# Two image buffers for the signs, x pieces loaded without round trips, and a last stage in place

**Profiler page.** One profiled execution on the slowest core, in us unless ns is written; L12 is line 12 of the kernel. 1 busy time (PEld: TensorE's weight loads), 2 busy tenths in 40 slices (PEclk: granted clock), 3 DMA queues, 4 the chain that ended last, 5 costly groups with the idle time before them and its releaser, 6 DMA issues. The chain is left out here.

```text
span 1356.1 us, 34077 instructions
## 1 busy us (share of the span) xinstructions
PE 1187.9 (88%) x12850; PEld 935.9 (69%) x12850; DVE 1026.2 (76%) x1771; ACT 889.0 (66%) x1574; POOL 433.0 (32%) x476
## 2 busy tenths in 40 slices
PE   0899979999999999999999999888899997999800
PEld 0555568999999999999999999644455554555500
DVE  6777458999999999999999999277566733163494
ACT  0677887888888888888888886104414255666292
POOL 6200044466565556556556553100000010000010
PEclk9999989999999999999999999878989998999955
DMA  9988853553454454544444441387775230000079
GB/s 329 419 275 334 339 189 93 131 145 97 135 141 102 135 138 109 131 134 112 131 133 113 136 126 53 146 342 249 239 251 196 70 123 0 1 0 0 0 313 401
DMA packets 146920, 220.73 MB, mean 163 GB/s; under 512 B 115000, under 2 KB 116196, under 8 KB 142176
## 3 DMA queue, kind: packets, MB, share of 16 engines
q1 hardware_dynamic: 135696, 151.97, 37.2%
q0 software_dynamic: 6480, 47.19, 9.2%
q10 hardware_dynamic: 4608, 19.67, 3.7%
HBM read 131.58 MB, written 86.93 MB: 161 GB/s over the span
## 5 line engine op out<-in xcount | busy, mean ns | idle before, releaser
L1771 PE MATMUL b_conv_bank<-b_sign,wsign 128*128 (+1 forms) x1728 | 296.4, 328 | 10.5 <-ACT b_sign L1550 7.7
L1771 PEld LDWEIGHTS b_conv_bank<-b_sign,wsign 128*128 128x128 bf16 x1728 | 168.5, 98 | 141.5 <-issue 29.5
L824 POOL TENSOR_TENSOR b_vacc<-b_vacc 128x576 f32<-128x576 f32 x128 | 180.2, 1408 | 193.9 <-ACT b_vacc L919 193.1
L1060 PE MATMUL b_bank<-b_tkh,x_first 96*96 96x100 f16 x1536 | 220.5, 210 | 2.4 <-DVE b_tml L1041 2.4
L1062 PE MATMUL b_bank<-b_tkh,x_first 96*96 96x100 f16 x1536 | 220.2, 209 | 0.0
L1061 PE MATMUL b_bank<-b_tkl,x_first 96*96 96x100 f16 x1536 | 220.2, 209 | 0.0
L1060 PE MATMUL b_bank<-x_first,b_tmh 96*96 96x200 f16 x768 | 194.4, 253 | 15.4 <-DVE b_yl L1025 10.1
L1018 DVE SCALAR_TENSOR_TENSOR b_value_sum<-b_vin,value_taps,b_value_sum 128x576 f32<-128x576 f32 x256 | 206.3, 806 | 0.0
L1060 PEld LDWEIGHTS b_bank<-b_tkh,x_first 96*96 96x96 f16 x1536 | 192.8, 126 | 3.9 <-DVE b_tml L1041 2.7
L1062 PEld LDWEIGHTS b_bank<-b_tkh,x_first 96*96 96x96 f16 x1536 | 192.9, 126 | 0.0
L1062 PE MATMUL b_bank<-x_first,b_tml 96*96 96x200 f16 x768 | 192.8, 251 | 0.0
(11 more groups left out here) (234 smaller groups left out, 2755.1 us busy)
## 6 DMA issues: line engine op xcount, KB each, us to landing
b_vin<-value_projection_scratch SPq DMA_DIRECT2D x32, 686.0 KB, 5.6
keys_scratch<-b_khl SPq DMA_DIRECT2D x24, 784.0 KB, 5.3
value_projection_scratch<-b_vout ACTq DMA_DIRECT2D x24, 784.0 KB, 6.2
x_first<-keys_scratch SPq DMA_DIRECT2D x128, 147.0 KB, 3.0
x_first<-in_x SPq DMA_DIRECT2D x128, 144.0 KB, 5.2
values_scratch<-b_vacc SPq DMA_DIRECT2D x32, 576.0 KB, 3.5
out<-xs SPq DMA_DIRECT2D x25, 576.0 KB, 7.2
b_x<-in_x POOLq DMA_DIRECT2D x9, 1536.0 KB, 19.6
```

The lines of the kernel that those rows point to most:

```text
L824: nc.gpsimd.tensor_tensor(whole, whole, room, ALU.add).then_inc(s_padd, 1)
L1060: nc.tensor.matmul(out, w_hi, m_hi, start=first, stop=False)
L1771: ins = nc.tensor.matmul(cbank[k % NBK][:, 0:CH].rearrange("p (r c) -> p r c", c=W), p["wsign"][nth // NIMG][:, t * C:(t + 1) * C], padded ...
```

**Starting point.**

- time, median of 3: 1356.58 us (1354.13 to 1359.31)
- the profiled execution's own time: 1358.03 us
- its span in the profile: 1356.1 us
- granted TensorE clock, mean: 0.949
- TensorE matmul busy: 1187.9 us (88%)
- VectorE busy: 1026.2 us (76%)
- ScalarE busy: 889.0 us (66%)
- GpSimd busy: 433.0 us (32%)
- moved by DMA: 220.73 MB, mean 163 GB/s

**Reference program.**

```python
def batchnorm(x, gamma, beta):                       # over N, H and W
    mean = jnp.mean(x, axis=(0, 2, 3), keepdims=True)
    var = jnp.var(x, axis=(0, 2, 3), keepdims=True)
    return (x - mean) * lax.rsqrt(var + EPS) * gamma + beta

def _L1_conv_ref(x, w1, gamma1, beta1, w2, gamma2, beta2):
    identity = x
    out = conv3x3(sign(x), bin_weight(w1))           # bin_weight: sign(w) * mean |w| of the filter
    out = batchnorm(out, gamma1, beta1)
    out = conv3x3(sign(out), bin_weight(w2))
    out = batchnorm(out, gamma2, beta2)
    return out + identity

# x: (4, 128, 96, 96) float32; _gn normalises over groups of four channels
x = x + _L0_conv_ref(_gn(x), ...)                    # attention over channels; its result is x1
x = x + _L1_conv_ref(_gn(x), ...)                    # the part in which the change acts
```

**Patch.**

- A second tile for signs, over the room that later receives returned x1, serves the first and the third convolution. ScalarE's signs for images 1 to 3 then wait for the convolution two before, not the one before. It writes one sign piece, not two, after each of the last copies of an image.
- Each x piece has a semaphore of its own. GpSimd issues the four x loads of an image, and the four stores of x1, without waiting for each to land; VectorE waits for a piece before it adds it.
- The statistics of the first three images of a batch norm are aggregated while the fourth is under way, and the fourth's are joined to them by the formula for two sets; alpha squared and alpha times gamma are formed early.
- The last stage works in place: ScalarE scales x1 in its own tile, and VectorE adds y times a factor to it. The scaled y had four slots in the sign tile; these now take four returned pieces of x1. A fifth goes into the tile of the first convolution's weights. So 12 pieces return before the last stage and four during it.
- The first piece of the last stage is done and stored in four parts.

```diff
...
@@ -1416,6 +1416,7 @@
         NPC = 8
         FQ = HW // NPC
         back = sb("b4_back", [C, 5, FQ])
+        sg2 = back[:].rearrange("p a n -> p (a n)").bitcast(BF16)[:, 0:PADN]
         NR = 8
         NP = H // NR
         bn = sb("b4_bn", [C, NCH, 6])
@@ -1428,6 +1429,9 @@
         r1 = sb("b4_r1", [C, NIMG])
         nmr1 = sb("b4_nmr1", [C, NIMG])
         ab = sb("b4_ab", [C, 2, 2])
+        three = sb("b4_first_three", [C, 2])
+        fourth = sb("b4_fourth", [C, 2])
+        known = sb("b4_known", [C, 2, 2])
         cb = sb("b4_cb", [C, NIMG])
         gmean = sb("b4_gmean", [C, C])
         RC = VSLOTS * VP
@@ -1440,7 +1444,7 @@
         s_c = sem("b4_constants_in")
         s_z = sem("b4_pads_zeroed")
         s_v = [sem(f"b4_values_in{k}") for k in range(VSLOTS)]
-        s_x = [sem(f"b4_x_in{b}") for b in (1, 2, 3)]
+        s_x = [sem(f"b4_x_piece_in{r}") for r in range(RND)]
         s_xst = sem("b4_x1_stored")
         s_pm = sem("b4_proj_chunk_summed")
         s_cm = sem("b4_conv_chunk_summed")
@@ -1465,11 +1469,15 @@
         X1_STATS = [NCH + b * 2 * NCH - (RC if b else 0) for b in range(NIMG)]
 
         pieces = [(2, NPC - 1)] + [(2, q) for q in range(NPC - 1)] + [(b, q) for b in (3, 0, 1) for q in range(NPC)]
-        NT = 4
-        t_of = [sg[:].bitcast(F32)[:, n * FQ:(n + 1) * FQ] for n in range(NT)]
+        PARTS = 4
+        flat_sg = sg[:].bitcast(F32)
         flat_vs = vs[:].rearrange("p a n -> p (a n)")
         early = {(0, q): back[:, q, :] for q in range(5)}
         early.update({(0, 5 + n): flat_vs[:, n * FQ:(n + 1) * FQ] for n in range(2)})
+        early[0, 7] = p["weights"][:]
+        in_signs = {(1, n): flat_sg[:, n * FQ:(n + 1) * FQ] for n in range(4)}
+        signs_read = [-(-(n + 1) * FQ * 2 // (WP * ROWS)) for n in range(4)]
+        early.update(in_signs)
 
         def x1_of(b, q):
 
@@ -1479,6 +1487,10 @@
 
         def padded(t):
             return t.rearrange("p (r c) -> p r c", c=WP)
+
+        def signs_of(nth):
+
+            return padded(sg2 if nth in (0, 2) else sg[:])
 
         block = ctx.enter_context(nc.Block())
 
@@ -1496,26 +1508,32 @@
                     sp.wait_ge(s_pm, r * RC + (NCH + (k + 1 - VSLOTS) * VP))
                     sp.sem_inc(s_carry, 1)
                     load(ds(r * (RC * CH) + (HW + k * VP * CH), VP * CH), k)
+            for k in range(PARTS):
+                b, q = pieces[0]
+                part = slice(k * FQ // PARTS, (k + 1) * FQ // PARTS)
+                sp.wait_ge(s_fo, k + 1)
+                sp.dma_start(d["out"][:, b, q * FQ:(q + 1) * FQ][:, part], x1_of(b, q)[:, part]).then_inc(s_out[0], 16)
             for n, (b, q) in enumerate(pieces):
-                sp.wait_ge(s_fo, n + 1)
-                sp.dma_start(d["out"][:, b, q * FQ:(q + 1) * FQ], x1_of(b, q)).then_inc(s_out[n], 16)
-            for s_one in s_out:
+                if n:
+                    sp.wait_ge(s_fo, n + PARTS)
+                    sp.dma_start(d["out"][:, b, q * FQ:(q + 1) * FQ], x1_of(b, q)).then_inc(s_out[n], 16)
+            sp.wait_ge(s_out[0], PARTS * 16)
+            for s_one in s_out[1:]:
                 sp.wait_ge(s_one, 16)
 
         @block.gpsimd
         def _(pool):
-            for k in (0, WP - 1):
-                nc.gpsimd.memset(sg[:, k * WP:(k + 1) * WP], 0.0).then_inc(s_z, 1)
-                nc.gpsimd.memset(padded(sg[:])[:, 1:WP - 1, k:k + 1], 0.0).then_inc(s_z, 1)
+            for t in (sg2, sg[:]):
+                for k in (0, WP - 1):
+                    nc.gpsimd.memset(t[:, k * WP:(k + 1) * WP], 0.0).then_inc(s_z, 1)
+                    nc.gpsimd.memset(padded(t)[:, 1:WP - 1, k:k + 1], 0.0).then_inc(s_z, 1)
 
             def load_x(b):
 
 
-                with pool.Fori(0, RND) as r:
-                    piece = ds(r * (RC * CH), RC * CH)
-                    pool.dma_start(xs[:, b % 2, piece], d["x_c"][:, b, piece]).then_inc(s_x[b - 1], 16)
-                    pool.wait_ge(s_x[b - 1], r * 16 + 16)
-                    pool.sem_inc(s_carry, 1)
+                for r in range(RND):
+                    piece = slice(r * RC * CH, (r + 1) * RC * CH)
+                    pool.dma_start(xs[:, b % 2, piece], d["x_c"][:, b, piece]).then_inc(s_x[r], 16)
 
             load_x(1)
             for b in range(2):
@@ -1524,20 +1542,24 @@
                     pool.sem_inc(s_carry, 1)
                     piece = ds(r * (RC * CH), RC * CH)
                     pool.dma_start(d["x1"][:, b, piece], xs[:, b, piece]).then_inc(s_xst, 16)
-                    pool.wait_ge(s_xst, r * 16 + (b * RND * 16 + 16))
-                    pool.sem_inc(s_carry, 1)
+                pool.wait_ge(s_xst, (b + 1) * RND * 16)
                 pool.wait_ge(s_sg, (b + 1) * NP)
                 pool.wait_ge(s_bn, X1_STATS[b])
                 load_x(b + 2)
             pool.wait_ge(s_pm, NIMG * NCH)
+            pool.wait_ge(s_cm, (NIMG - 1) * NCH)
             for b, q in list(early) + late:
+                if (b, q) == (0, 7):
+                    pool.wait_ge(s_cm, NIMG * NCH)
+                if (b, q) in in_signs:
+                    pool.wait_ge(s_cm, (2 * NIMG - 1) * NCH + min(NCH, signs_read[q]))
                 if (b, q) in late:
                     pool.wait_ge(s_out[pieces.index((b + 2, q))], 16)
                 pool.dma_start(x1_of(b, q), d["x1"][:, b, q * FQ:(q + 1) * FQ]).then_inc(s_back[b * NPC + q], 16)
 
         @block.scalar
         def _(act):
-            act.wait_ge(s_z, 4)
+            act.wait_ge(s_z, 8)
 
             def root(n, dst, src):
                 act.wait_ge(s_sq, n)
@@ -1545,9 +1567,10 @@
 
             def sign(src, nth, r, **affine):
 
-                if nth:
-                    act.wait_ge(s_cm, (nth - 1) * NCH + min(NCH, ((r + 1) * NR + 1) // ROWS + 1))
-                nc.scalar.activation(padded(sg[:])[:, 1 + r * NR:1 + (r + 1) * NR, 1:1 + W],
+                old = nth - 2 if nth < NIMG else nth - 1
+                if old >= 0:
+                    act.wait_ge(s_cm, old * NCH + min(NCH, ((r + 1) * NR + 1) // ROWS + 1))
+                nc.scalar.activation(signs_of(nth)[:, 1 + r * NR:1 + (r + 1) * NR, 1:1 + W],
                                      src[:, r * NR * W:(r + 1) * NR * W].rearrange("p (r c) -> p r c", c=W),
                                      ACT.Sign, **affine).then_inc(s_sg, 1)
 
@@ -1581,10 +1604,9 @@
                     if b + 1 < NIMG and k > last:
                         if k == last + 1:
                             act.wait_ge(s_ready, b + 2)
-                        for r in range(2 * (k - last - 1), 2 * (k - last)):
-                            x1_sign(b + 1, r)
+                        x1_sign(b + 1, k - last - 1)
                 if b + 1 < NIMG:
-                    for r in range(2 * (RC - 1), NP):
+                    for r in range(RC - 1, NP):
                         x1_sign(b + 1, r)
             root(1, col[:, 0, 4:5], col[:, 0, 3:4])
             act.wait_ge(s_ready, NIMG + 1)
@@ -1612,10 +1634,11 @@
             root(3, col[:, 1, 4:5], col[:, 1, 3:4])
             act.wait_ge(s_ready, NIMG + 2)
             for n, (b, q) in enumerate(pieces):
-                if n >= NT:
-                    act.wait_ge(s_fo, n + 1 - NT)
-                nc.scalar.activation(t_of[n % NT], y_of(b)[:, q * FQ:(q + 1) * FQ], ACT.Identity,
-                                     scale=ab[:, 1, 0:1], bias=cb[:, b:b + 1]).then_inc(s_t, 1)
+                if b < 2:
+                    act.wait_ge(s_back[b * NPC + q], 16)
+                for k in range(PARTS if n == 0 else 1):
+                    x1 = x1_of(b, q)[:, k * FQ // PARTS:(k + 1) * FQ // PARTS] if n == 0 else x1_of(b, q)
+                    nc.scalar.activation(x1, x1, ACT.Identity, scale=r1[:, b:b + 1], bias=cb[:, b:b + 1]).then_inc(s_t, 1)
 
         @block.vector
         def _(dve):
@@ -1670,19 +1693,37 @@
                 step(V.tensor_tensor(dev[:, b:b + 1], dev[:, b:b + 1], dev[:, b:b + 1], ALU.mult))
                 step(V.tensor_tensor(var[:, 0, b:b + 1], dev[:, b:b + 1], mv[:, b, 1:2], ALU.add))
 
+            def three_images(which):
+
+                al, ga = (p[name][:, which:which + 1] for name in ("alpha", "gamma"))
+                dve.wait_ge(s_bn, X1_STATS[NIMG - 1] + RC if which == 0 else (3 * NIMG - 1) * NCH)
+                step(V.bn_aggr(three[:], bny[:, 0:(NIMG - 1) * NCH, :].rearrange("p a b -> p (a b)")))
+                step(V.tensor_scalar(mv[:, NIMG + which, :], three[:], (NIMG - 1) / NIMG, None, ALU.mult))
+                step(V.tensor_tensor(known[:, which, 0:1], al, al, ALU.mult))
+                step(V.tensor_tensor(known[:, which, 1:2], al, ga, ALU.mult))
+
             def batch_norm(which):
 
-                al, ga, be = (p[name][:, which:which + 1] for name in ("alpha", "gamma", "beta"))
+                be = p["beta"][:, which:which + 1]
+                both = mv[:, NIMG + which, :]
                 mean, var_y = (mv[:, NIMG + which, k:k + 1] for k in range(2))
```

(61 more changed lines are left out.)

**After the run.** The kernel now needs 1.6% less time.

| | before | changed |
|---|---|---|
| time, median | 1355.36 us (1349.52 to 1359.31, 4 runs) | 1332.25 us (1330.59 to 1335.09, 4 runs) |
| ratio | | 0.984, 95% interval 0.981 to 0.987 |
| span of the profiled execution | 1356.1 us | 1330.2 us |
| mean granted TensorE clock | 0.949 | 0.957 |

The account below looks back on a forecast made before the run. TensorE was taken to pace the convolutions except at image changes, then normalisation constants on VectorE, then a DMA-bound last stage. Terms 8.7 + 3.6 + 4.2 + 2.0 + 7.3 = 25.8 us, from 1356.6 to about 1330.8; predicted 1330, range 1321 to 1339.

Parts of the forecast that it names:

- The constants: Both batch norms: aggregating over 24 chunks instead of 96 takes about a quarter of 2.77 us, 2.1 us off twice, 4.2 in all.
- The first store in parts: Start of the last stage: storing the first piece in quarters starts the first store 2.0 us earlier, counted as 2.0 us.
- The late x: First convolution, third image: x without round trips and additions piece by piece bring x in before it is wanted, 8.7 us off.
- The boundaries: Next two image changes, TensorE idle 2.6 and 2.8 us: second sign tile and one piece per copy save 3.6 us.
- The returns: Last stage, bound by DMA engines: five of nine late returns move ahead of it, 2.95 MB, 7.3 us off.
- The rival: Last stage, nine late returns put back: VectorE bounds it, returns hide, under 1.5 us longer; no chance given.
- The way to a slower kernel: Projections: unthrottled x loads hold up value chunks 11.7 us for each of three images, ending at 1366; slower given 0.02.

**Why the prediction was right, and where its steps missed.**

The prediction was 1330 us, 1321 to 1339; the time is 1332.25 us. The gain of 23.1 us has three causes of about the same size, 7 us each. Five more pieces of x1 come back before the last stage, whose length is set by the bytes that its DMA engines move: with these returns alone taken back the stage was 6.9 us longer. VectorE no longer waits for all of an image's x: with the old loop of loads and this wait put back the first convolution was 7.5 us longer. ScalarE puts one sign piece before each copy, not two: with two put back it was 6.9 us longer. The two last together are 14.4 us, and the first convolution got 13.9 us shorter; each of these two differences is of one trace and holds up to 1.5 us of scatter. The constants of the two batch norms gave 3.4 us more, read from the two timelines; no run took them back.

That the sum came as near as it did is in part luck. At the first two changes of an image the prediction counted TensorE's idle time alone, 8.7 and 2.6 us, and the two stretches got 10.2 and 4.4 us shorter, 3.3 us more than counted. At the last change it took a gain of 1.0 us and there was a loss of 1.6 us. The first store in parts was to give 2.0 us and cost 0.5 us.

**The late x, put at 8.7 us: right in kind, too large for its place.** The prediction read 8.7 us of idle TensorE before image 2's projections as x that came too late, in four round trips. With x in time but two sign pieces before each copy, the stretch from image 0's first convolution matmul to image 1's was 56.03 us, where the kernel before took 61.92: x in time was worth 5.9 us there. Taking back this part of the change, the old loop of loads and the wait for all of x, cost 7.5 us in one trace, at other images than in the trace before, and 11.7 us in the time, of which the trace shows no more than those 7.5 in the convolution and 2.4 ahead of the first projection, in code that is the same. Which half of the edit helps was not asked, and it is the additions: with the serial loop of loads kept and only the additions going piece by piece, the stretches from image 0 to 1 and from 1 to 2 were 51.74 us, as in the changed kernel. With the round trips in unrolled form and the addition waiting for all of x, they were 52.3 and 52.6 us. The margin was small: from the first load of image 1's x to the last of image 2's GpSimd took 72.7 us unrolled, 76.4 us in the loop and 82.6 us in the kernel before, and only with 82.6 us did VectorE wait for the x of image 2.

**The boundaries, put at 3.6 us: mis-sized, and one with the wrong sign.** The prediction took the 2.6 us of idle between image 1 and 2, and a part of the 2.8 us at the last boundary, as ScalarE put two sign pieces before each copy. Its mechanism held, but with two sign pieces a copy both first boundaries are longer, by 4.3 and 3.4 us. A part of this stands behind the idle time, which the prediction did not count: six projections behind the wait of 2.60 us took 3.89 us in the kernel before, at a granted clock of 0.54, where twelve took 4.80 us in the changed one, at 1.00. At the first boundary this hold-up lay under the longer wait for x, where no row shows it; it would have come out as soon as x was in time. The second sign tile, which the prediction named beside the order, brings nothing: with one tile all three stretches were the same to 0.01 us.

At the last boundary the change lost 1.6 us. No projection follows there, and TensorE has three banks to fill. ScalarE now has eight sign pieces to write behind its last copy of the third image, and the fourth image's copies stand behind them. The timelines and windows of the changed kernel:

```profile
1075.94 6.72 ACT L1573 ACTIVATE b_sign<-xs,b_neg_mean 128x768 bf16<-128x768 f32 x8
...
1083.26 32.78 PE L1822 MATMUL b_conv_bank<-b_sign,first_weights 128*128 x189 [3.32 <-ACT x_first L1592]
```

```profile
1080.00:1083.30 3.30, 0.04 (x1) 0.04 (x1) 0.01 (x1) 3.30 (x7) 0.00 (x0) 1.00 1.03 423
1083.30:1088.00 4.70, 4.70 (x19) 2.44 (x20) 2.03 (x4) 0.95 (x3) 0.00 (x0) 0.64 1.02 412
1088.00:1095.00 7.00, 7.00 (x45) 4.14 (x43) 2.45 (x5) 2.40 (x5) 0.00 (x0) 1.00 0.02 5
```

The one idle stretch of 3.3 us is followed by 4.7 us in which the granted clock is 0.64, for the most part at the lower of the two levels, 1.2 GHz. In the kernel before the idle time was cut into pieces of 0.2 to 2.1 us and the clock stayed at 1.00:

```profile
1098.00:1101.20 3.20, 1.10 (x7) 0.44 (x5) 0.00 (x0) 3.20 (x6) 0.00 (x0) 1.00 0.00 1
1101.20:1106.00 4.80, 4.65 (x27) 2.59 (x27) 2.60 (x5) 1.49 (x4) 0.00 (x0) 1.00 0.01 3
```

With two sign pieces a copy put back and all else as changed, the stretch from image 2's first matmul to the group variance was 86.0 us again instead of 87.6. The Trainium skill, "TensorE: Matmul & The Clock Gate", Part 1, says of that clock that "the default state is throttled, and activity releases the throttle"; the trace agrees, 0.64 behind the wait and 1.00 after that.

**The constants, put at 4.2 us: 3.4 us.** The aggregate went from 2.77 to 0.82 us, near the quarter that was estimated: 1.95 us off. Joining the two sets takes small steps of its own, and the whole stretch got 1.7 us shorter at each batch norm; the prediction priced the aggregate and left these steps out.

**The first store in parts, put at 2.0 us: wrong.** The prediction took an earlier first store for an earlier end. The first store did come earlier, but the parts run the DMA engines at 131 and 210 GB/s over the first 6 us, and the second piece is issued 0.7 us later than without parts. Over the first 10 us of the stage they moved 235 GB/s, and 259 GB/s with the first piece whole; 24 GB/s over 10 us are 0.24 MB, an estimate of 0.6 us at the 407 GB/s that follow. With the first piece whole the stage was 57.6 us, not 58.2. So the parts cost about 0.5 us; the figure without them is of one trace.

**The returns, put at 7.3 us: right.** With nine pieces of x1 returned during the last stage, as before, in place of four, the stage was 6.9 us longer (65.10 against 58.16). 2.95 MB at the 421 GB/s of that run's windows are 7.0 us. The rival was VectorE, which the chain of waits of the changed kernel names to its last instruction, though that one ends 13.4 us before the span; it was busy 5.62 and 4.25 of 10 us in that run's stretches from 1310 and from 1320 us, and the DMA engines were full. The kernel before took 64.59 us for the stage, as much as this run without the 0.5 us of the parts: working in place gained nothing but the room for the returns. The Trainium skill, "DMA: Bandwidth & Descriptors", Specifications, gives a ceiling of 435 GB/s for the ports to SBUF, and 421 to 423 GB/s are near it; its limit of about 358 GB/s for the HBM of a core is 716 GB/s of a stack divided by two cores, and with one core in use this kernel goes beyond it.

**The way to a slower kernel:** the prediction feared that x loads issued together would hold up the chunks of values that the projections need. It did not come. The x pieces issued together took 12.0 us in the median to land, not 5.7, and TensorE had no idle gap while they moved, between 930 and 945 us.

**What to carry to other kernels.**

An idle gap that the trace gives to one cause can hide a second one under it. Take the stretch from one milestone to the next in both versions, and ask what would end last once the first cause is gone. Count with an idle gap of TensorE what its matmuls lose behind it at the lower clock, 1.5 us behind 2.6 us here. Where a transfer is serial but each part comes sooner than it is used, waiting part by part is enough, and issuing it all at once added nothing here. In a stage that its DMA engines bound, count bytes: moving a transfer out of it pays by its bytes over the rate, and an earlier first store pays only if the engines are kept full from then on.

**What the runs showed of the hardware.**

Waiting in a loop over a register on GpSimd's queue took longer than the same waits unrolled with constants: the intervals between the first x loads were 9.8 and 6.5 us in the loop and 9.2 and 5.8 us unrolled, about 0.7 us a trip.

The lower clock behind an idle stretch also moved a stretch that nothing had changed. From the group mean of image 0 to its first convolution matmul it took 5.86 us in the changed kernel and 6.81 us with only the first piece of the last stage made whole, which comes 350 us later. Both idle 3.69 us before the group mean; in the 2 us after it the granted clock was 0.77 in the one trace and 0.50 in the other.
